# Other start addresses in SBUF for the streamed operands of a PE-bound kernel: x at 32 bytes, h and the FFN's inner product at 16 bytes past a multiple of 512

**Trace summary.** One profiled execution on the slowest core, in us unless ns is written; L12 is line 12 of the kernel. 1 busy time (PEld: TensorE's weight loads), 2 busy tenths in 40 slices (PEclk: granted clock), 3 DMA queues, 4 the chain that ended last, 5 costly groups with the idle time before them and its releaser, 6 DMA issues.

```text
span 718.3 us, 9919 instructions
## 1 busy us (share of the span) xinstructions
PE 707.8 (99%) x3182; PEld 587.4 (82%) x3182; DVE 530.4 (74%) x893; ACT 241.2 (34%) x404; POOL 24.2 (3%) x38
## 2 busy tenths in 40 slices
PE   8999999999999999999999999999999999999995
PEld 8788888888888888888888888888888888888875
DVE  5898677776768768677786777767687686777665
ACT  3542323423233342333333233232333324233321
POOL 4000000000000000000000000000000000000000
PEclk9999999999999999999999999999999999999998
DMA  8925415253251633416254162542526344160502
GB/s 259 183 88 113 112 34 137 75 121 113 54 121 58 135 99 88 107 41 149 82 117 117 28 139 66 124 110 62 113 58 139 95 96 114 33 146 19 118 1 60
DMA packets 115136, 70.49 MB, mean 98 GB/s; under 512 B 7345, under 2 KB 106161, under 8 KB 115121
## 3 DMA queue, kind: packets, MB, share of 16 engines
q1 hardware_dynamic: 112432, 68.20, 39.4%
q10 hardware_dynamic: 2528, 2.10, 0.9%
q0 software_dynamic: 160, 0.01, 0.0%
HBM read 37.77 MB, written 16.78 MB: 76 GB/s over the span
## 4 chain that ended last, share of the span: by engine, by line
PE 95%; DVE 1%; ACT 0%; issue 0%; DVEq 0%
PE pj L779 95%; DVE stats L459 0%; DVE h L588 0%; DVE yT L656 0%; DVE y L659 0%; DVE y L627 0%; DVE gate L621 0%; DVE gate L615 0%; DVE gate L654 0%; ACT gate L429 0%; DVE y L647 0%; DVE y L633 0%; DVE yT L645 0%; DVE wz_lo L520 0%; DVE mean_rstd L469 0%
## 5 line engine op out<-in xcount | busy, mean ns | idle before, releaser
L575 DVE SCALAR_TENSOR_TENSOR zh<-pj,bias,z 128x512 f32<-128x512 f32 x64 | 48.1, 751 | 104.5 <-PE pj L779 95.2
L395 ACT ACTIVATE z<-pj,bias 128x512 f32<-128x512 f32 x64 | 44.0, 688 | 236.0 <-PE pj L779 236.0
L779 PE MATMUL pj<-xT_hi,wz_hi 128*128 128x512 f32 (+1 forms) x260 | 100.6, 387 | 0.3 <-DVE wz_lo L520 0.3
L779 PE MATMUL pj<-xT_hi,wz_lo 128*128 128x512 f32 (+1 forms) x260 | 100.3, 386 | 0.0
L779 PE MATMUL pj<-xT_hi,wh_hi 128*128 128x512 f32 (+1 forms) x260 | 100.3, 386 | 0.0
L779 PE MATMUL pj<-xT_lo,wz_hi 128*128 128x512 f32 (+1 forms) x260 | 100.3, 386 | 0.0
L779 PE MATMUL pj<-xT_hi,wh_lo 128*128 128x512 f32 (+1 forms) x260 | 100.3, 386 | 0.0
L779 PE MATMUL pj<-xT_lo,wh_hi 128*128 128x512 f32 (+1 forms) x260 | 100.3, 386 | 0.0
L779 PE MATMUL pj<-h_hi,wg_hi 128*128 128x512 f32 (+1 forms) x256 | 99.3, 388 | 0.0
L779 PE MATMUL pj<-h_lo,wg_hi 128*128 128x512 f32 (+1 forms) x256 | 99.2, 387 | 0.0
L779 PE MATMUL pj<-h_hi,wg_lo 128*128 128x512 f32 (+1 forms) x256 | 99.2, 387 | 0.0
(11 more groups left out here) (94 smaller groups left out, 1119.7 us busy)
## 6 DMA issues: line engine op xcount, KB each, us to landing
x_q<-in_L_attn_x_dram SPq DMA_DIRECT2D x64, 256.0 KB, 5.2
x_tok<-in_L_attn_x_dram SPq DMA_DIRECT2D x15, 1024.0 KB, 5.3
xn_q<-x_tok SPq DMA_DIRECT2D x240, 64.0 KB, 2.1
out_dram<-y SPq DMA_DIRECT2D x60, 256.0 KB, 4.2
gate<-in_L_attn_W_g_dram SPq DMA_DIRECT2D x4, 256.0 KB, 8.3
x_tok<-in_L_attn_x_dram SPq DMA_DIRECT2D x2, 256.0 KB, 4.0
x_tok<-in_L_attn_x_dram ACTq DMA_DIRECT2D x2, 256.0 KB, 4.4
hid<-in_L_ffn_Ws_dram SPq DMA_DIRECT2D x4, 128.0 KB, 5.9
```

Source lines behind the costliest of these rows:

```text
L395: act.activation(z[:, c % 2, :], u[:, :], ACT.Sigmoid, bias=bias[:, c:c + 1]).then_inc(z_a_ready, 1)
L575: dve.scalar_tensor_tensor(zh[:, c % 2, :], pj_bank(Z_H + 2 * c + 1)[:, :], bias[:, K + c:K + c + 1], z[:, c % 2, :], ALU.add, ALU.mult).t ...
L779: mm = pe.matmul(dst, st, mv, start=(i == 0 and j == 0), stop=end)
```

**Starting point.**

| | before |
|---|---|
| time, median of 3 runs (lowest, highest) | 720.27 us (720.01, 720.71) |
| the profiled execution: its time, its span | 720.12 us, 718.3 us |
| PE (matmul) busy | 707.8 us, 99% |
| PEld (weight load, overlaps PE) busy | 587.4 us, 82% |
| VectorE busy | 530.4 us, 74% |
| ScalarE busy | 241.2 us, 34% |
| mean granted TensorE clock | 0.997 of full speed (2.4 GHz) |

**Computes.**

```python
xn = layernorm(x)
z  = sigmoid(xn @ W_z + b_z)                 # 512 -> 256 fast and 256 slow features
h  = scan(1 - z, z * (xn @ W_h + b_h))       # h[t] = (1-z[t])*h[t-1] + z[t]*ht[t]
attn = sigmoid(h @ W_g + b_g) * h
hid  = relu(xn @ Ws1) ** 2                   # 512 -> 256
ffn  = hid @ Ws2 + routed                    # routed is zero unless a weight is exactly 1
out  = x + attn + ffn
```

**Change tried.** The hi and lo parts of x, of h and of hidT each become two views into one tensor. It begins `first` elements late and is padded so that the whole takes a multiple of 512 bytes. The three first offsets are 8, 4 and 4 elements of 4 bytes. The weights stay where they were, all tensors allocated behind move on by 512 to 1536 bytes, and no instruction is added or taken away.

```diff
-        xT_hi, xT_lo = sb("xT_hi", [P, K, TOK], F32R), sb("xT_lo", [P, K, TOK], F32R)
-        h_hi, h_lo = sb("h_hi", [P, K, TOK], F32R), sb("h_lo", [P, K, TOK], F32R)
-        hidT_hi, hidT_lo = sb("hidT_hi", [P, KF, TOK], F32R), sb("hidT_lo", [P, KF, TOK], F32R)
+        def pair_at(name, chunks, first):
+
+            both = sb(name, [P, first + 2 * chunks * TOK + 512 // 4 - first], F32R)[:, first:first + 2 * chunks * TOK]
+            both = both.rearrange("p (a k t) -> p a k t", a=2, k=chunks)
+            return both[:, 0, :, :], both[:, 1, :, :]
+
+        xT_hi, xT_lo = pair_at("xT_hi_lo", K, 32 // 4)
+        h_hi, h_lo = pair_at("h_hi_lo", K, 16 // 4)
+        hidT_hi, hidT_lo = pair_at("hidT_hi_lo", KF, 16 // 4)
```

**Forecast.** TensorE was taken as the bound: matmuls times start distance, plus some 15 us. From 720 us, a third of the 13.3 ns over 3072 matmuls, 14 us, was taken off: 706 us, range 684 to 721 us.

**Effect.** The kernel now needs 2.4% more time.

The changed kernel takes 737.8 us (median of four runs; 737.78 to 737.97) against 720.19 us (median of four) for the kernel before, a ratio of 1.0245 with a 95% interval of 1.023 to 1.026: 17.6 us slower. The profiled execution spans 736.0 us, before 718.3 us.

A forecast was written before the change was run, and what follows sets the result against it.

The forecast's parts named there:

- the change can act only through the distance between two starts: Whole kernel: time is the number of TensorE matmuls times the distance between their starts, plus some 15 us.
- some 15 us at the ends: Kernel's ends: time added to the number of matmuls times the distance between two starts, some 15 us.
- each matmul pays 13.3 ns, however long, 41 us in all: All 3072 matmuls: 13.3 ns each beyond one cycle a token, a price of changing matmuls, 41 us.
- other starts shorten them: Matmul changes: if stream and weight reads meet on the same raster, other starts shorten the 13.3 ns; all gone, 679 us.
- a third, 4.5 ns each or 14 us: All 3072 matmuls: likeliest case, a third of the 13.3 ns goes, saving 14 us, to 706 us.
- the hopeful sign: Matmul spacing: new starts shorten the distance between matmuls, 14 us in the likeliest case; chance of faster 0.60.
- slower: Whole kernel: the changed kernel takes longer than before, by 20 us in the strongest way; chance 0.11.
- The strongest way to slower: Streamed rows of 2048 bytes: 33 units of 64 bytes instead of 32, 6.7 ns each, 20 us more, 741 us.
- What VectorE and ScalarE pay for new starts is nothing: VectorE and ScalarE accesses to the moved elements: they leave PE no waits, so small changes there cost nothing.

**Why the prediction was wrong.**

The cause of the 17.6 us: the change moved the streamed operands in SBUF but left the weights where they were. With the streams starting 32 bytes (x) and 16 bytes (h and the FFN's inner product) late, and the weights still at multiples of 512 bytes, the distance between the starts of two matmuls of 512 tokens rose from 226.7 to 233.3 and 231.7 ns. Moving the weights and the streams together by 32 bytes left the kernel at 720.5 us, moving the weights alone by 32 bytes took it to 740.2 us, and moving x alone to 732.8 us.

- *TensorE bounds the kernel, and the change can act only through the distance between two starts.* Right. PE holds 95% of the chain after as before, no wait was added, VectorE's and ScalarE's busy times moved by 0.1 us, and the distances give the loss, 18.1 us worked out for 17.6 measured. Only the "some 15 us at the ends" beside it was too small: 3072 matmuls of 226.7 ns are 696 us, which leaves 24 us of the 720; the forecast was reckoned down from 720 us and did not use it. With shared tensors but no offset the kernel took 720.2 us, so nothing else in the change has a price.
- *Beside one cycle a token, each matmul pays 13.3 ns, however long, 41 us in all.* Right for the sizes that the kernel before uses, 256 and 512 tokens, and between them: in blocks of matmuls by themselves, with 384 tokens from the old start, the distance was 173.3 ns, which is 384 tokens at 0.417 ns and 13.3 ns. "However long" goes too far: with 128 tokens from the old start it was 110.6 ns, 57.3 ns beyond one cycle a token. Nor does it hold off that start. At 32 bytes the part beyond one cycle a token was 10.0 ns with 256 tokens, 13.3 ns with 384 and 20.0 ns with 512.
- *If these 13.3 ns come from the read of the stream meeting the read of the weights because both start on a common raster (multiples of the same number of bytes), other starts shorten them; a third, 4.5 ns each or 14 us, was taken as likeliest.* This step failed, in its sign: the new starts added 6.7 ns (x) and 5.0 ns (h, inner product) to each matmul. The placings of the two operands do bear on each other, but the old one, with both at multiples of 512 bytes, was already as cheap as any: of 22 placings tried with 512 tokens none went below 226.7 ns, and 14 lay at 229 to 238 ns. The prediction had a trace in which all operands stood alike, so it could not tell what a common raster did; it took the hopeful sign, and left "slower" a chance of 0.11.
- *The strongest way to slower: a stream that starts within a 64-byte unit touches one unit more, 6.7 ns each, 741 us.* Near in time, but by luck: the mechanism is wrong. In the blocks by themselves, x starting 32 bytes into a unit cost 4.1 ns less with 256 tokens (116.7 against 120.8), nothing with 384 (173.3 both) and 6.7 ns more with 512. And in the kernel with everything late by 32 bytes each stream touches that further unit, at 226.7 ns.
- *What VectorE and ScalarE pay for new starts is nothing.* Right: their busy times moved by 0.1 us each.

The Trainium skill, page "TensorE: Matmul & The Clock Gate", section "Back-to-back issue gap", says that the spacing of a stream of weight loads and matmuls is set by both, pipelined. The traces agree: the start of the weights alone moved the spacing by 6.7 ns.

The Trainium skill, page "SBUF — State Buffer", section "A bandwidth-pool intuition that's wrong (but worth ruling out)", lists a second, independent read port for the weights beside the one of the streamed operand. If independent means that neither read's placing can matter to the other, the runs differ from it here, and they decide: for these float32r operands, with all other engines at rest, the weights' start alone changed the distance from 226.7 to 233.3 ns, and moving the streams by the same 32 bytes brought it back to 227.5 ns.

What stays open is why the two placings bear on each other: no run looks inside, and that it is the two reads that meet is not shown. It is not the plain difference of the two starts, since x late by 16 bytes with the weights at 0 cost 231.9 ns, and x at 32 with the weights at 16, the same difference, 226.9 ns; and with both late by 16 bytes, no difference at all, it was 230.2 ns. Where the remaining 13.3 ns come from is open too.

**What to carry to other kernels.**

Where matmuls follow each other without waits, keep the streamed operands and the weights at multiples of 512 bytes; here no placing tried with 512 tokens was faster than that plain one. Moving both together is not always free: both late by 32 bytes cost the kernel nothing that shows (720.5 us), but both late by 16 bytes gave 230.2 ns a matmul in the blocks. A pad that shifts one kind of operand alone can cost 2 to 3% without a trace in any wait, and shows only in the distance between two starts. To learn whether a placing matters, vary it in blocks of matmuls by themselves, both operands of it: a sweep of one start alone would have taught the wrong rule here.

**What the hardware showed that was not expected.**

- The 64-byte raster is not the one that counts. With the weights at a multiple of 512 bytes, a stream late by 64, 96 or 128 bytes cost 229.0, 233.5 and 233.3 ns; only 256, 512 and 1024 bytes (227.1, 226.7, 226.7) came back to the old distance.
- The worst start was 4 bytes late: 238.1 ns, 11.4 ns above the best. That would be 35 us in this kernel, as an estimate from 3072 matmuls.
- With 256 tokens, a late stream was a gain: 119.0 ns at 16 bytes and 116.7 ns at 32 bytes against 120.8 ns at 0 in the blocks, and 116.7 (h at 16 bytes) against 120.0 ns in the kernels. No run tried a kernel of 256-token products; two of them in place of one of 512 would take 233.4 ns, an estimate from the 116.7, more than 226.7.
- The other engines' use of SBUF did not show in the distance: 226.7 ns with VectorE busy for 74% of the time, and in the blocks with it at rest.
